# A graph network's edge sums: TensorE's loop turns once per 32 steps instead of once per 8

### Which function is being tuned?

```python
ex = jnp.exp(a - amax[dst])
den = jax.ops.segment_sum(ex, dst, num_segments=n)
alpha = ex / (den[dst] + 1e-16)
...
h = jnp.concatenate([hs, hv.reshape(e, H, AV * 3)], axis=-1)
agg = jax.ops.segment_sum(alpha * h, dst, num_segments=n)
```

### Which lines change?

TensorE's loop in the sums turns once per 32 steps, so that its body holds four rounds of eight steps. The eight group numbers of the first round are loaded at the start of the turn, as before. Those of each later round are loaded after the sixth step of the round before it. The load of the bound at every fourth step, the waits and the matmuls are as before.

```diff
+
+    ROUNDS = 4
...
             def steps(i):
-                groups = loaded(pe, k.step_group, i, U, 0, GROUPS - 1, COUNTED)
-                for par in range(U):
-                    if par % H == 0:
-
-                        last = pe.value_load(k.step_group[0:1, bass.ds(i + (par + H - 1), 1)], min_val=0, max_val=GROUPS - 1)
-                        pe.wait_ge(s_near, last + 1)
-                        pe.wait_ge(s_far, (last + 1) * NF)
-                    sums(i, par, groups[par])
+
+                numbers = lambda r: loaded(pe, k.step_group, i + r * U, U, 0, GROUPS - 1, COUNTED)
+                groups = numbers(0)
+                for r in range(ROUNDS):
+                    j = i + r * U
+                    for par in range(U):
+                        if par % H == 0:
+
+                            last = pe.value_load(k.step_group[0:1, bass.ds(j + (par + H - 1), 1)], min_val=0, max_val=GROUPS - 1)
+                            pe.wait_ge(s_near, last + 1)
+                            pe.wait_ge(s_far, (last + 1) * NF)
+                        sums(j, par, groups[par])
+                        if par == U - 3 and r < ROUNDS - 1:
+                            following = numbers(r + 1)
+                    groups = following
 
             steps(0)
-            with pe.Fori(U, STEPS - U + 1, U) as i:
+            with pe.Fori(ROUNDS * U, STEPS - ROUNDS * U + 1, ROUNDS * U) as i:
                 steps(i)
```

### Where does the old version spend its time?

One profiled execution on the slowest core, in us unless ns is written; L12 is line 12 of the kernel. 1 busy time (PEld: TensorE's weight loads), 2 busy tenths in 40 slices (PEclk: granted clock), 3 DMA queues, 4 the chain that ended last, 5 costly groups with the idle time before them and its releaser, 6 DMA issues. The chain is left out here.

```text
span 4156.6 us, 115368 instructions
## 1 busy us (share of the span) xinstructions
PE 3839.1 (92%) x25478; PEld 3028.2 (73%) x25479; DVE 3616.9 (87%) x9462; ACT 3200.6 (77%) x10415; POOL 2713.1 (65%) x2782
## 2 busy tenths in 40 slices
PE   6899999999998699999999999999999999929999
PEld 3455555555556388888888888888888888828885
DVE  5699999999977599999999999999999999957773
ACT  3699999999974288888888888888888888826661
POOL 0677777777740377777777777777777777526650
PEclk8899999999997799999999999999999999959995
DMA  6333333333331333343333333333333333337761
GB/s 203 86 71 71 70 70 71 70 70 70 71 85 27 92 104 107 107 108 108 107 107 105 108 108 108 108 106 105 108 108 108 107 106 106 84 117 223 214 179 39
DMA packets 491208, 428.23 MB, mean 103 GB/s; under 512 B 261906, under 2 KB 396668, under 8 KB 491004
## 3 DMA queue, kind: packets, MB, share of 16 engines
q0 software_dynamic: 119808, 204.63, 19.5%
q1 hardware_dynamic: 364140, 212.80, 18.3%
q10 hardware_dynamic: 7184, 9.93, 0.8%
HBM read 324.76 MB, written 92.43 MB: 100 GB/s over the span
## 5 line engine op out<-in xcount | busy, mean ns | idle before, releaser
L689 POOL DMA_INDIRECT e_msg<-table_src,e_ends x832 | 845.2, 1016 | 446.6 <-issue 274.1
L699 POOL DMA_INDIRECT e_far<-table_dst,e_ends x832 | 821.8, 988 | 253.6 <-issue 233.8
L280 POOL DMA_INDIRECT e_rows<-table,e_src x832 | 816.4, 981 | 251.2 <-issue 191.9
L732 PE MATMUL psum<-ident,e_q 128*128 128x128 f32 (+1 forms) x4992 | 704.7, 278 | 114.8 <-ACT e_t L843 88.4
L843 ACT COPY e_t<-psum 128x512 f32<-128x512 f32 (+1 forms) x1248 | 688.6, 587 | 149.3 <-PE psum L732 148.3
L732 PEld LDWEIGHTS psum<-ident,e_q 128*128 128x128 f32 (+1 forms) x4992 | 552.2, 139 | 280.7 <-ACT e_t L843 238.2
L333 PE MATMUL psum<-e_msg,e_sel 128*128 128x384 f32 x2048 | 730.8, 500 | 1.5 <-DVE agg L454 1.5
L333 PEld LDWEIGHTS psum<-e_msg,e_sel 128*128 128x128 f32 x2048 | 368.9, 190 | 264.4 <-issue 57.9
L386 ACT ACTIVATE e_msg<-e_wsv,e_sh 128x64 f32<-128x64 f32 x1536 | 391.2, 335 | 2.7 <-DVE e_wsv L432 2.6
L377 ACT ACTIVATE e_x<-e_rows,e_sh 128x160 f32 x1024 | 351.3, 416 | 0.1
L1212 PE MATMUL psum<-s_rhs,s_sel 128*128 x2048 | 297.5, 307 | 50.2 <-ACT s_rhs L1239 28.2
(11 more groups left out here) (251 smaller groups left out, 9383.2 us busy)
## 6 DMA issues: line engine op xcount, KB each, us to landing
values<-e_outv SPq DMA_DIRECT2D x208, 320.0 KB
s_value<-values SPq DMA_DIRECT2D x208, 320.0 KB, 3.4
e_rows<-table,e_src POOLq DMA_INDIRECT x832
e_rbf<-in_ea_q SPq DMA_DIRECT2D x208, 64.0 KB
e_msg<-table_src,e_ends POOLq DMA_INDIRECT x832
e_far<-table_dst,e_ends POOLq DMA_INDIRECT x832
agg<-n_zero ACTq DMA_DIRECT2D x1, 9600.0 KB, 39.0
e_y<-in_ea_g SPq DMA_DIRECT2D x208, 36.0 KB
```

Source lines behind the costliest of these rows:

```text
L280: pool.indirect_dma_start(out=rows[:, par, lane, :], out_offset=None, in_=k.table0[:, :], in_offset=bass.IndirectOffsetOnAxis(ap=src[:, pa ...
L689: pool.indirect_dma_start(out=msg[:, par, lane, :], out_offset=None, in_=k.table_src[:, :], in_offset=bass.IndirectOffsetOnAxis(ap=ends[:, ...
L699: pool.indirect_dma_start(out=far[:, slot, lane, :], out_offset=None, in_=k.table_dst[:, :], in_offset=bass.IndirectOffsetOnAxis(ap=ends[: ...
L732: ins = pe.transpose(turn_ps[bank][0:m, lane * P:(lane + 1) * P], src[:, lane, lo:lo + m], k.ident[:, :])
```

### How long did it take before?

| | |
|---|---|
| time, median of 3 runs | 4162.55 us (4161.48 to 4164.49) |
| the profiled execution: its own time | 4158.4 us |
| the profiled execution: span of the trace | 4156.6 us |
| mean granted TensorE clock | 0.957 |
| layer 1's sums, first to last matmul of L1212 | 3727.4 to 4052.6 us |
| L1212 matmul records in the whole span | 2048, busy 297.5 us, idle before them 50.2 us |
| TensorE busy in the layer-1 edge stage, 3500 to 3550 us | 47.95 of 50 us |
| in the sums, 3900 to 3950 us: TensorE, VectorE, ScalarE, GpSimd busy | 45.4, 39.4, 33.0, 30.7 of 50 us |
| the same stretch: granted clock, DMA share, rate | 1.00, 0.75, 211 GB/s |

### What was expected?

The prediction took TensorE, with its pauses at loop turns, to set the end of layer 1's sums. Saving about 0.8 us at 24 of 31 pauses, 19 us, gave 4145 us, between 4138 and 4160 us.

### Did it help?

Change in run time: -0.47%.

| | before | changed |
|---|---|---|
| median of 6 runs, us | 4164.02 (4161.48 to 4168.62) | 4141.8 (4132.58 to 4151.4) |
| ratio, 95% interval | | 0.9953 (0.9942 to 0.9963) |
| the profiled execution: own time, span, us | 4158.4, 4156.6 | 4142.95, 4141.2 |
| layer 1's sums, first matmul to the end of the last, us | 325.6 | 308.4 |

The ratio is about 20 us of 4164, and its interval reaches from 15 to 24 us. The two profiled executions differ by 15.5 us, and their stages of the sums by 17.2 us; the medians also hold what differs from run to run ahead of this stage, which began between 3721.7 and 3735.7 us in the eight traces of this case. The executions of the changed kernel spread over 19 us, so the stage's length is the sharper measure in all that follows.

A forecast was written before the change was run, and what follows sets the result against it.

The forecast's parts named there:

- 24 x 0.8 = 19 us: Layer 1's sums: 24 of 31 TensorE pauses lose about 0.8 us each, 19 us in all.
- TensorE with its pauses bounds the stage: Layer 1's sums: TensorE, busy 227.6 us and idle 22.8 us from 3800 to 4050 us, sets the stage's end.
- the suppliers keep up: Layer 1's sums: GpSimd with 90.8 us and ScalarE with 79.9 us idle in 250 us do not become the limit.
- the pause is TensorE's own queue, made of jump and loads: At TensorE's loop turn: 0.9 us go to loading eight numbers, loading the bound and jumping back.
- the releaser which the profile names, VectorE's select matrix, is not the cause: At the turn: the select is ready at 3911.29 us, TensorE starts at 3912.18 us, so the select does not hold it.
- The 0.1 us left per seam: At the 24 turns losing the jump: about 0.1 us stays, as VectorE's select is ready only when the last matmul ends.
- The seven jumps that stay: TensorE's loop in the sums: 7 loop boundaries remain of 31 pauses; only the other 24 were counted as gain.
- The split 0.3 us for the jump alone: At TensorE's turn: the jump's share is 0.3 us, read from the first pause, 0.61 us, entered without a jump.
- The case built on it: At the 24 seams: if the loads stay in sight, only the jump goes, saving 24 x 0.3 = 7 us.
- Slower through stalls of the longer body: Fourfold loop body stalls on instructions: nothing saved, 2 us lost at each of 8 turns, 4179 us; slower by over 0.2%: 0.08.

### Why was the prediction right, and where its terms were off?

The main cause of the faster time: TensorE is the engine that sets the stage of the sums, and 24 of its 31 pauses shrank from 0.91 to 0.21 us. That is 24 x 0.70 = 16.8 us, of which the seven pauses that stay gave 0.8 us back. In the traces the stage is 17.2 us shorter. 1.4 us of that are the clock and not the change: at the stage's start the granted clock stayed at 0.50 for 3.3 us in the changed kernel's trace and for 6.1 us in that of before. The whole kernel took 0.9953 times its former time. The prediction had 4145 us, and 4141.8 us were measured; it added up a gain of 24 x 0.8 = 19 us, which is 3 us more than the 15.8 us that the stage won without the clock. That the median fell by more than this, some 20 us, is within what the runs scatter.

Point by point:

- **That TensorE with its pauses bounds the stage** held. Every kernel whose pauses were longer or shorter had its stage move with them: 31 pauses of about 0.48 us gave 311.5 us, 31 of 0.91 us 325.6 us, and VectorE's loop changed alone, with pauses of 1.27 us at three turns of four, 336.3 us.
- **That the suppliers keep up** held. From 3800 to 4030 us of the changed kernel GpSimd still had 79.1 us and ScalarE 66.6 us idle.
- **That the pause is TensorE's own queue, made of jump and loads**, held for the greater part, and two experiments split it. With only the jump gone the pause fell from 0.91 to 0.53 us; with only the numbers' load moved and all jumps kept it fell to 0.48 us; with both, 0.21 us. The two halves are of about equal size. They need not add up to the 0.70 us that both together saved, since VectorE's select stops the pause at 0.21 us (see the 0.1 us below), and the kernel with the load moved alone also copies eight registers at each turn.
- **That the releaser which the profile names, VectorE's select matrix, is not the cause** was right for the wait itself and wrong as far as it let VectorE out of the account. How long TensorE pauses depends on how far ahead it could prepare its last step, and that is set by when VectorE finishes the select matrix of that step. That the one sets the other is read from two leads, not from more. With only VectorE's loop changed, to turn once per 32 steps and load its numbers after the sixth step, that lead fell from 0.87 to 0.52 us, the pause rose from 0.91 to 1.27 us at three turns of four, and the kernel became 0.3% slower (ratio 1.003, 1.0017 to 1.0044).
- **The 0.1 us left per seam** was mis-sized: it is 0.21 us. With it the prediction's saving per turn, 0.8 us, became 0.70 us. At these seams VectorE's select decides: in the changed kernel it ends at 3902.27 us and TensorE starts at 3902.47 us, and again at 3911.68 and 3911.88 us; at all 24 it starts 0.20 to 0.26 us behind the select's end. The estimate had the select ready in time but left out the 0.2 us that pass between its end and TensorE's start. Without that wait nothing is won either: with VectorE's loop changed as well, the select ends 1.0 us ahead of TensorE's start, and the stage is 308.2 us all the same. I read that as TensorE's own work at the seam, which takes as long with less lead.
- **The seven jumps that stay** were taken as unchanged at 0.91 us. The first, which is entered without a jump back, is 0.79 us, the second 0.94 us and the other five 1.08 us. That is 7.1 us together, against 6.3 us at the same steps before, so they give back 0.8 us. No run tells why the five are longer; a loop body of four rounds has it in every form tried (1.01 to 1.09 us once the stage runs evenly), and the body of one round does not.
- **The split 0.3 us for the jump alone**, read from the first pause, was near: 0.38 us. The case built on it, a gain of 7 us if the loads stayed in sight, came out at 9.7 us of the stage.
- **Slower through stalls of the longer body** did not happen inside it: 64 records take 9.2 us in every round once the stage runs evenly. At the jumps there is 0.17 us more, against the 2 us per turn that this case took.

The rows that follow are the ones that the point on the 0.1 us rests on: VectorE and TensorE at a seam of the changed kernel.

```profile
...
3901.52 0.75 DVE L1270 SCALAR_TENSOR_TENSOR s_sel<-s_dst_all,step_base,psum 128x512 f32<-128x512 f32 x1 [0.98 <-PE psum L1214]
...
```

```profile
3902.47 9.20 PE L1214 MATMUL psum<-s_rhs,s_sel 128*128 x64 [0.22 <-DVE s_sel L1270]
3911.88 9.18 PE L1214 MATMUL psum<-s_rhs,s_sel 128*128 x64 [0.21 <-DVE s_sel L1270]
```

The Trainium skill, in "DMA: Bandwidth & Descriptors", section "Latency and other measured facts", puts the floor of a `tensor_load`, which is what I take these loads into registers to be, at about 600 ns. The traces here show no duration of one load; what they show is that a load taken away from the seam saves 0.43 us, and that two in a row cost 0.46 to 0.53 us beyond a lead of 0.9 us, which does not contradict it. The same skill says in "TensorE: Matmul & The Clock Gate", section "Architectural detail: the array is 16× 32×32, not 1× 128×128", that TensorE's queue holds 64 instructions. In this kernel the lead is about 0.9 us, the time of six matmul records, so it is not that depth that ends it here; I read it as ended by the select matrix that is not made yet.

### What carries over to other kernels?

When an engine pauses at each turn of its loop and the named releaser had been done earlier, the jump and the loads of registers at the turn are the suspects: move the load of the next round's numbers a few steps ahead, alone among the queued work, and unroll so that most jumps go; each gave about 0.4 us per turn here. How much of this work shows depends on how far ahead the engine may run, so a change to the engine that feeds it can lengthen the pause even though that engine's own pause gets shorter (0.66 us instead of 0.98 us here). Expect the gain to stop at the next limit: here the select matrix left 0.21 us of each pause. And check where such a load reads: moving it is worth nothing if the new place costs more than the seam did.

### What did the runs show of the hardware that was not expected?

- A load of eight numbers into TensorE's registers from a row read one element off a multiple of eight cost a pause of 1.03 us; read from another row at a multiple of eight, none. Both the row and the offset differ between the two kernels (4192.16 and 4146.48 us), so which of them matters was not told apart.
- Two loads in a row, of eight numbers and of one, show 0.46 to 0.53 us, at the seam as after the sixth step. The load of eight alone after the sixth step shows nothing, nor does the load of one alone ahead of the fifth.
- The pause at a turn and the time by which the select matrix of the step before it is ready early add up to 1.76 to 1.82 us, in the kernel before and in the one with VectorE's loop alone changed, whether that time is 0.87 or 0.52 us. I read the sum as what the turn takes TensorE's queue, and the pause as the part that is not hidden.
- Of the profile rather than of the chip: pauses below about 0.15 us are not shown as idle in the timeline, and 256 records "without a pause" had lost 0.75 us.
